# First half's routing and first group's state moved into the second half of the gate scores' pass

## The edit

The gate scores' pass and the first group are woven together. In the second half of the pass ScalarE normalises all four tiles of a group (before: two, and VectorE the other two), and VectorE does the choice of the first half there, and the state, `make_x1` and `make_z` of group 0. TensorE's products for group 0's state stand in the pass as well. The pass uses the PSUM banks from 2 on (banks 6 and 7 once, not in turn). The folding of the weights (`bT`, `skip_w`, `lam_b`, `w13`) goes from VectorE to GpSimd. The first half's pad rows are stored from ScalarE's queue during the pass; the small constants and `x` have another order of loads.

The ranks of the first half are computed before group 0, its slot table in group 0; before, these stood behind group 0 and in group 1. Those of the second half stand within groups 3 and 4, and its slot table is in group 5; before, behind group 3 and in group 4. The matrix of the rank product has 2^17 on its diagonal and -1 below, so that the sum of a row that chose the expert is larger by `PICKED`; the multiplication of the slots by the choice goes, and so does one subtraction in `r_slots`. The choice is taken from the replaced values directly, without the second operand and without transposition. The slots of a half are released in four pieces of eight tiles. The two matmuls by zero ahead of each group's down products go; the first product of a bank starts it in their place.

```diff
+    PICKED = float(2 ** 17 + 1)
+    GONE = -9e29
...
-                    sp.wait_ge(a0_xn_dve, n - 3)
+                    sp.wait_ge(a0_xn_dve, min(n - 3, FIRST))
                     sp.wait_ge(a0_xn_act, n - 3)
                 load_x(n, n % GROUPS)
 
-            for n in range(GROUPS):
...
+            for n in range(6):
                 load_x_a0(n)
...
+            for n in range(6, 11):
+                load_x_a0(n)
...
+            for n in range(11, 14):
                 load_x_a0(n)
...
+            for n in range(14, GROUPS + 4):
+                load_x_a0(n)
 
             sp.wait_ge(routing_consts_made, 1)
-            for k, (lo, hi) in enumerate(((OWN - 1, FIRST_HALF), (FIRST_HALF, LATE_PAIRS_AT))):
-                sp.dma_start(sorted_rows[lo * P:hi * P, :].rearrange("(t p) w -> p t w", p=P),
-                             pad_row.unsqueeze(1).to_broadcast([P, hi - lo, ROW])).then_inc(padded[k], 16)
+            store_pads(sp, 1)
...
+            pool.wait_ge(small_loaded, 16 * SMALL)
+            for c in range(DC):
+                last = nc.gpsimd.tensor_scalar(bT[:, c, :], bT[:, c, :], ssmw_col[:, c:c + 1], None, ALU.mult)
+            last.then_inc(bT_folded, 1)
+            nc.gpsimd.tensor_tensor(skip_w[:, :], skip_w[:, :], ssmw_row, ALU.mult).then_inc(skip_folded, 1)
+            pool.wait_ge(lam_ready, 1)
+            nc.gpsimd.tensor_scalar(lam_b[:, :], lam_b[:, :], lam[:, :], None, ALU.mult).then_inc(lam_spread, 1)
+            pool.wait_ge(consts_loaded, 16 * CONSTS)
+            for c in range(DC):
+                for m in range(2):
+                    nc.gpsimd.tensor_scalar(w13[:, m, c, :], w13[:, m, c, :], ffnw_col[:, c:c + 1], None, ALU.mult)
+                last = nc.gpsimd.tensor_scalar(w13_last[:, c, :], w13_last[:, c, :], ffnw_col[:, c:c + 1], None, ALU.mult)
+            last.then_inc(w13_folded, 1)
+
             for half in range(HALVES):
                 pool.wait_ge(padded[half], 16)
-                pool.wait_ge(routing_done, half + 1)
                 for t in range(HT):
+                    if t % SLOT_PIECE == 0:
+                        pool.wait_ge(slots_ready, half * SLOT_PIECES + t // SLOT_PIECE + 1)
...
-                for t in range(GT // 2, GT):
+                for t in range(GT // 2 if g < FIRST else 0, GT):
...
+            def make_scores(half):
+                of_half = slice(half * HW, (half + 1) * HW)
+                act.wait_ge(logits_kept, (half + 1) * FIRST)
+                nc.scalar.activation(scores[:, of_half], logits[:, of_half], ACT.Sigmoid).then_inc(scores_ready, 1)
...
+                if g == 4:
+                    act.wait_ge(routing_consts_made, 1)
+                    store_pads(act, 0)
+                if g == FIRST:
+                    make_scores(0)
+                    act.wait_ge(small_loaded, 16 * SMALL)
+                    nc.scalar.activation(lam[:, :], loglam[:, :], ACT.Sigmoid).then_inc(lam_ready, 1)
+                if g == 10:
+                    xT_copy(0)
+                if g == 14:
+                    rms_z(0)
             a0_keep_logits(GROUPS - 1)
...
+            make_scores(1)
...
-                normalise(rows_of[g // 8][:, g % 8 * GT:(g % 8 + 1) * GT, 0:D], xr[g % 4], g, GT // 2
-                          ).then_inc(a0_xn_dve, 1)
+                if g < FIRST:
+                    normalise(rows_of[g // 8][:, g % 8 * GT:(g % 8 + 1) * GT, 0:D], xr[g % 4], g, GT // 2
+                              ).then_inc(a0_xn_dve, 1)
...
-            def r_select():
+            def r_select(half):
                 step.wait()
-                tt(sel_et.rearrange("p (e t) -> p t e", t=HT), te(repl), te(masked), ALU.not_equal
-                   ).then_inc(sel_et_ready, 1)
-                do(tt(sel, repl, masked, ALU.not_equal))
+                tsc(sel, repl, GONE, None, ALU.is_lt).then_inc(sel_ready, 1)
+                do(nc.vector.scalar_tensor_tensor(picked, repl, GONE, scores[:, half * HW:(half + 1) * HW],
+                                                  ALU.is_lt, ALU.mult))
 
             def r_slots(half, b):
 
                 r = slice(512 * b, 512 * (b + 1))
-                counts, ranks = ps[:, 2 + 2 * b, :], ps[:, 3 + 2 * b, :]
+                at_bank = 4 + 2 * b if half == 0 else 0
+                counts, ranks = ps[:, at_bank, :], ps[:, at_bank + 1, :]
                 dve.wait_ge(ranks_ready, 2 * half + b + 1)
                 do(nc.vector.tensor_tensor_scan(work[:, r], restart_et, counts, 0.0, ALU.mult, ALU.add))
                 do(nc.vector.tensor_copy(ne[:, b * 512 // HT:(b + 1) * 512 // HT],
                                          work[:, r].rearrange("p (e t) -> p e t", t=HT)[:, :, HT - 1]))
-                do(tt(work[:, r], work[:, r], counts, ALU.subtract))
-                step.done(tt(work[:, r], work[:, r], ranks, ALU.add))
-                step.wait()
+                do(tt(work[:, r], work[:, r], ranks, ALU.add))
                 dve.sem_inc(ranks_used, 1)
...
-                do(tt(slot_t, slot_t, sel, ALU.mult))
-                for t in range(HT):
+
+            def r_top_slots(half, j):
+
+                tiles = range(j * SLOT_PIECE, (j + 1) * SLOT_PIECE)
+                for t in tiles:
                     last = nc.vector.max(top_slots[:, t * K:(t + 1) * K], te(slot_t)[:, t, :])
                 do(last)
-                step.done(tsc(slots[:, half * HT:(half + 1) * HT, :].rearrange("p t k -> p (t k)"), top_slots, -1.0,
-                              None, ALU.add))
+                of_piece = slice(j * SLOT_PIECE * K, (j + 1) * SLOT_PIECE * K)
+                tsc(slots[:, half * HT:(half + 1) * HT, :].rearrange("p t k -> p (t k)")[:, of_piece],
+                    top_slots[:, of_piece], -PICKED, None, ALU.add).then_inc(slots_ready, 1)
 
             def r_weights(half):
-                do(tt(te(wt), scores_of(half), te(sel), ALU.mult))
-                do(nc.vector.tensor_reduce(den, te(wt), AX_X, ALU.add))
+                do(nc.vector.tensor_reduce(den, te(picked), AX_X, ALU.add))
...
-                if g == 0:
-                    r_choice(0, s)
-                for half, after in ((0, 1), (1, 4)):
-                    if g == after and s == 0:
-                        r_slot_table(half)
-                        r_weights(half)
-                    if half == 1 and g == after and s == 1:
-                        r_tile_experts()
+                if g == 0 and s == 0:
+                    r_slot_table(0)
+                    r_top_slots(0, 0)
+                elif g == 0 and s == 1:
+                    for j in range(1, SLOT_PIECES):
+                        r_top_slots(0, j)
                 k = (CH * g + s - 12) // 2
                 if 0 <= k < 8 and s % 2 == 0:
                     r_choice(1, k)
-
-            def route_late(g):
-
-                if g in (0, 3):
-                    half = g // 3
-                    r_slots(half, 0)
-                    r_slots(half, 1)
-                    r_bases(half)
+                if g == 3 and s == 3:
+                    r_weights(1)
+                if g == 5 and s == 0:
+                    r_slot_table(1)
+                elif g == 5 and s == 1:
+                    for j in range(SLOT_PIECES):
+                        r_top_slots(1, j)
+                elif g == 5 and s == 2:
+                    r_tile_experts()
+
+            def route_late(g, s):
+
+                if g in (3, 4) and s == 6:
+                    r_slots(1, g - 3)
+                if g == 4 and s == 7:
+                    r_bases(1)
...
+            for g in range(-4, GROUPS - 2):
+                if g + 2 >= 0:
+                    a0_normalise(g + 2)
+                if g + 4 < GROUPS:
+                    a0_stats(g + 4)
+                if g + 2 in (7, 15):
+                    a0_mean_square((g + 2) // 8)
+                if g + 2 == 8:
+                    a0_inverse(0)
+                if g in (8, 9, 10, 11):
+                    r_choice(0, g - 8)
+                if g == 11:
+                    bu_scale(0)
+                    dve.wait_ge(lam_spread, 1)
+                    scan(0)
+                if g == 12:
+                    r_choice(0, 4)
+                    r_choice(0, 5)
+                if g == 13:
+                    r_choice(0, 6)
+                    dve.wait_ge(skip_folded, 1)
+                    make_x1(0)
+            a0_inverse(1)
+            r_choice(0, 7)
             make_z(0)
+            r_weights(0)
+            for b in range(2):
+                r_slots(0, b)
+            r_bases(0)
...
-                cols = sel_et[:, 512 * b:512 * (b + 1)]
-                mm(ps[:, 2 + 2 * b, :], ones_bf[:, :], cols, start=True, stop=True)
-                mm(ps[:, 3 + 2 * b, :], before[:, :], cols, start=True, stop=True).then_inc(ranks_ready, 1)
...
-                    for b in range(2):
-                        mm(ps[:, 6 + b, :], zeros_bf[:, :],
```

(105 more changed lines are left out.)

93 lines of the change are left out of this document (37 added, 56 removed).

## The program it belongs to

```python
xn = layernorm(x)                                   # x: 16 x 512 x 256, flattened to 8192 rows
u  = rmsnorm(xn, ssm_norm_w)                        # branch 1: a linear state, then a gated FFN
h_t = sigmoid(log_lambda) * h_{t-1} + u_t @ B.T     # 64 states, a scan over each 512-row sequence
x1 = xn + h @ C.T + D_skip * u
z  = rmsnorm(x1, ffn_norm_w)
a  = x1 + (silu(z @ w1.T) * (z @ w3.T)) @ w2.T      # 688 hidden columns
scores = sigmoid(xn @ gate_w.T)                     # branch 2: 32 experts in 8 groups of 4
sc = scores + bias                                  # 4 best groups (by the sum of their two best),
tki = top_8(sc masked to those groups)              # then the 8 best experts of each row
w  = 2.5 * scores[tki] / sum(scores[tki])
routed = sum over the 8 of w * (silu(xn @ Wg.T) * (xn @ Wu.T)) @ Wd.T      # 128 inner columns
shared = (silu(xn @ sg.T) * (xn @ su.T)) @ sd.T     # 256 columns
out = x + a + routed + shared
```

## The kernel as it stood

| what | value |
|---|---|
| time, median of 3 runs (lowest to highest) | 1754.75 us (1754.2 to 1756.26) |
| the profiled execution: its own time, its span | 1752.88 us, 1751.1 us |
| busy over the span: PE, DVE, ACT, POOL | 1609.1, 995.7, 625.9, 1031.2 us |
| 20 to 60 us (most of the gate scores' pass), busy in 40 us | DVE 32.50, ACT 33.34, PE 24.70 us |
| end of the gate scores' pass: last logits copied | 63.01 us |
| choice of the first half on VectorE, begin, and end of its last operation | 93.55, 137.48 us |
| slot table of the first half: table, the 32 sorts behind it | 150.00 to 160.43, then 3.08 us |
| weights of the first half, begin, and end of its last operation | 163.85, 168.34 us |
| 320 to 360 us (group 4): PE busy, granted clock | 27.21 us, 0.87 |
| 480 to 520 us: PE busy, granted clock | 16.25 us, 0.73 |

### Profiler output for the unedited kernel

One profiled execution on the slowest core, in us unless ns is written; L12 is line 12 of the kernel. 1 busy time (PEld: TensorE's weight loads), 2 busy tenths in 40 slices (PEclk: granted clock), 3 DMA queues, 4 the chain that ended last, 5 costly groups with the idle time before them and its releaser, 6 DMA issues.

```text
span 1751.1 us, 26654 instructions
## 1 busy us (share of the span) xinstructions
PE 1609.1 (92%) x8042; PEld 1177.4 (67%) x8042; DVE 995.7 (57%) x2866; ACT 625.9 (36%) x1304; POOL 1031.2 (59%) x1042
## 2 busy tenths in 40 slices
PE   4495899799939999999999999999999999999996
PEld 3353455355528888888999999888888655555553
DVE  7588555833314444444555577666666446666665
ACT  6520222022214444444444444444444322222220
POOL 0001777777777777777000377767766277777771
PEclk9797999899969999999999999999999999999998
DMA  5993333236668999999655799999999744433331
GB/s 169 315 326 102 135 126 138 113 131 262 236 241 268 298 294 295 296 297 294 195 179 179 215 294 292 281 299 295 291 292 292 223 123 127 129 116 117 112 113 49
DMA packets 261951, 374.12 MB, mean 214 GB/s; under 512 B 29842, under 2 KB 226482, under 8 KB 261556
## 3 DMA queue, kind: packets, MB, share of 16 engines
q1 hardware_dynamic: 212420, 229.68, 41.7%
q0 software_dynamic: 49152, 142.67, 24.4%
q10 hardware_dynamic: 240, 0.07, 0.0%
HBM read 188.01 MB, written 184.29 MB: 213 GB/s over the span
## 4 chain that ended last, share of the span: by engine, by line
PE 67%; POOL 15%; DVE 9%; issue 5%; DMA 2%; ACT 1%; SPq 1%; DVEq 0%; ACTq 0%; POOLq 0%
PE ps L1468 29%; POOL sorted_rows L593 15%; PE ps L1482 13%; PE ps L1384 10%; PE ps L1456 7%; PE ps L1401 6%; DVE bn L790 1%; DVE big L1140 1%; PE ps L1342 1%; PE ps L1376 1%; DMA parts<-arena 1%; DVE xe L1140 1%; DMA big<-in_x 1%; PE ps L1366 1%; DVE arena L1115 0%
## 5 line engine op out<-in xcount | busy, mean ns | idle before, releaser
L604 POOL DMA_INDIRECT xe<-results,slots x384 | 389.2, 1014 | 325.3 <-DMA results<-arena 181.4
L1468 PE MATMUL ps<-arena 128*128 128x128 f32 (+1 forms) x2928 | 545.4, 334 | 11.0 <-DVE arena L1226 10.3
L1468 PEld LDWEIGHTS ps<-arena 128*128 128x128 f32 x2928 | 431.9, 191 | 99.8 <-ACT arena L740 61.1
L593 POOL DMA_INDIRECT sorted_rows<-big,slots x256 | 262.4, 1025 | 243.8 <-DVEq L985 166.1
L1226 DVE COPY arena<-big 128x512 f32 x366 | 153.3, 440 | 345.8 <-PE ps L1468 294.0
L593 POOL DMA_INDIRECT sorted_rows<-xe,slots x256 | 249.1, 973 | 78.0 <-issue 78.0
L1384 PE MATMUL ps<-arena,w 128*128 128x512 f32 x640 | 288.5, 593 | 0.0
L1482 PE MATMUL ps<-big,arena 128*128 x1088 | 280.0, 380 | 0.3 <-DVE arena L1234 0.3
L711 ACT ACTIVATE arena<-ps 128x512 f32<-128x512 f32 (+1 forms) x128 | 76.4, 597 | 528.1 <-PE ps L1384 485.0
L745 ACT ACTIVATE arena<-ps 128x256 f32<-128x256 f32 x272 | 104.5, 384 | 361.2 <-PE ps L1468 361.2
L1115 DVE TENSOR_TENSOR arena<-arena,ps 128x512 f32<-128x512 f32 x112 | 76.8, 687 | 269.3 <-ACT arena L711 267.7
(11 more groups left out here) (210 smaller groups left out, 1289.1 us busy)
## 6 DMA issues: line engine op xcount, KB each, us to landing
arena<-sorted_rows SPq DMA_DIRECT2D x272, 288.0 KB, 3.8
results<-arena SPq DMA_DIRECT2D x272, 256.0 KB, 3.9
big<-in_x SPq DMA_DIRECT2D x32, 512.0 KB, 5.0
sorted_rows<-big SPq DMA_DIRECT2D x1, 13536.0 KB, 73.5
sorted_rows<-big SPq DMA_DIRECT2D x1, 9216.0 KB, 32.2
xe<-results,slots POOLq DMA_INDIRECT x384, 4.2
out<-xe SPq DMA_DIRECT2D x48, 128.0 KB, 4.2
big<-in_wexp SPq DMA_DIRECT2D x1, 5632.0 KB
```

What stands on the lines that cost most here:

```text
L593: pool.indirect_dma_start(out=sorted_rows[0:(FIRST_HALF if half == 0 else NTILE) * P, :], out_offset=bass.IndirectOffsetOnAxis(ap=slots[:, ...
L604: pool.indirect_dma_start(out=gathered_at[place(i)][:, k, :], out_offset=None, in_=results[0:(FIRST_HALF if half == 0 else NTILE) * P, :], ...
L1468: last = mm(ps[:, 2 + n % 2, (2 * u + s) * P:(2 * u + end) * P], wgu[n % 2][:, s, at_w:at_w + INNER], rT[n % 2][:, (2 * c + s) * P:(2 * c ...
```

## Measured

The edit saved 1.3% of the run time.

| | before | after |
|---|---|---|
| time, median of 4 runs (lowest to highest) | 1755.26 us (1754.2 to 1756.26) | 1731.49 us (1731.28 to 1731.99) |
| ratio, 95% interval | | 0.9865 (0.9848 to 0.9882) |
| profiled execution: its own time, its span | 1752.88, 1751.1 us | 1731.99, 1730.2 us |
| group 0's first product (shared gate and value) | 85.47 us | 118.91 us |
| group 7's first product | 451.34 us | 452.68 us |

The kernel became faster by 1.35%, 23.8 us. A late group is one of groups 8 to 15, behind the expert phase.

The account below looks back on a forecast made before the run. The later of GpSimd's scatters and TensorE's dense groups was taken to set the experts' start: 44 us earlier, plus 4 for zero products, less some 5 for waits, gives 43 us gained; 1712 us predicted, range 1695 to 1733.

Parts of the forecast that it names:

- Two chains meet where the experts begin: Before the experts: GpSimd's scatters and TensorE's dense groups both end earlier, so experts start near 481 us, 44 us earlier.
- the 14.5 us behind the last scatter: Between last scatter and first expert product: the same 14.5 us stays, so scatters ending about 464 allow experts at 478.
- Group 0 starts about 9 us later: Start of the dense groups on TensorE: group 0 begins at 94 us instead of 85.47, with `make_z` estimated at 93 us.
- 5 us for waits between engines: In the fuller pass: some 5 us of waits between engines, taken off the 48 us gain to leave 43.
- The dense groups recover routing time: Dense groups: two stalls of about 10 us, some 10 of 20 us given back by second-half routing; end near 470 to 475.
- The end follows the experts: From the experts' start on: everything follows TensorE and shifts along with the 44 us earlier start.
- The zero products, 4 us in eight late groups: Eight late groups: dropping the zero products, 0.59 us a group, gives back about 4 us.
- The way to slower: Pass shares DMA with 9.2 MB of pads, group 0 held to 150 us, time about 1797 us; slower: chance 0.03.

## Looking back

### Why the prediction was right in direction and gave the change too much

**The main cause of the outcome.** Before the change TensorE stood idle ahead of the expert phase until GpSimd's scatters of the first half had landed and a store behind them was through. The change lets them begin at 138.3 us instead of 169.3, and they end before the dense groups do. That is worth 17.9 us: with the scatters alone held back by 38 us the first expert product returned from 507.51 to 525.41 us, where it was before (525.40), and the kernel took 1749.26 us (one run) beside 1753.77 of the kernel before. Another 2.8 us come from the products by zero in the last groups: put back alone, they brought the late groups from 44.01 us to 44.41 each. With 0.2 us in the expert phase these are the 20.9 us between the two profiled spans; the medians of the times are 23.8 us apart. Forecast were 43 us; the measured 1731.49 us lies inside the stated range, 1.5 us from its slow end. What is missing is the dense groups' part: group 0 started 25 us later than forecast, and the experts 26.5 us later (507.5 instead of 481).

**Two chains meet where the experts begin.** The structure is right: the later chain sets the start. It was forecast that both would end about 44 us earlier, nearly together. The scatters moved nearly so: first one forecast at 122 us, measured 138.3; last one forecast to be issued at about 461 and landed at 464, measured issue 469.9. The dense groups did not move: their last product ended at 495.2 us before and at 496.1 after, and they set the start now.

The forecast read the 14.5 us behind the last scatter as a fixed tail. The trace of the kernel before shows what it was made of:

```profile
495.21 1.29 DVE L1127 TENSOR_TENSOR arena<-arena,ps 128x512 f32<-128x512 f32 x2 [2.19 <-PE ps L1401]
...
510.95 1.97 SPq L479 DMA_DIRECT2D arena<-sorted_rows  x4
...
513.97 0.49 SPq L460 DMA_DIRECT2D parts<-arena  x1
...
523.53 0.60 ACT L740 ACTIVATE arena<-ps 128x512 f32<-128x512 f32 x1 [28.31 <-DMA parts<-arena]
```

Group 7's part was ready at 496.5 us. Its store stood in SyncE's program behind the loads of sorted rows, which wait for the scatters, so it was issued 17.5 us later, took 9.40 us, and ScalarE's first work for the experts waited for it. The two chains did not only meet, they stood in a row. TensorE's transposes of the first sorted rows ended at 515.1 us and ScalarE went on at 523.53; so, as an estimate from these rows, the store put ahead of the row loads would have let the experts of the kernel before begin some 8 us earlier without the rest of the change. No run tried it.

**Group 0 starts about 9 us later.** This is the step that failed. The forecast put `make_z` (the normalised input of group 0's products) at 93 us and group 0's first product at 94; measured were 113.5 and 118.9. The sum had counted the instructions added to VectorE (24 us of choice, 8 of state) and 5 us for waits between engines, but had no term for the transfers that the change moves into the pass: 9.2 MB of pad rows from ScalarE's queue at 30.8 us, and the large weights ahead of the x loads. The DMA share was 1.08 from 35 to 70 us, VectorE waited 17.05 us for one x load, and ScalarE 4.06 us to issue a small store. With the weights alone moved behind the x loads, group 0 began 7.9 us earlier and the kernel took 1722.96 us; with the pads alone moved to SyncE's queue behind them, 14.9 us earlier; with both, at 99.0 us. There `make_z` began at 93.3 us, where the forecast had it, so the sum of VectorE's work was right and 20 of the 25 us are the transfers'. The other 5 are the way from `make_z` to the product: 1 us forecast, 5.4 measured in the changed kernel and 5.7 in that run.

**It would not have been enough to see the pads.** Of the 20 us that group 0 lost to the transfers, no placement that was tried gave back more than 10.1 us at the first expert product: that was the one with only the weights moved. Taking the pads out of the pass did not bring the time down: from SyncE's queue, 1731.24 us, because the next x load and the loads of `rinv_b` stood behind 22.75 MB and group 2 waited for them; from ScalarE's queue late in the pass, 1744.88 us, because ScalarE could not issue its next small store for 27.5 us. The pads have to pass somewhere ahead of the scatters, and each place tried had its price. Whether another place has none was not tried.

**The dense groups recover routing time.** Right, and near in size. The forecast wrote that these groups stall twice by about 10 us for the first half's routing and lose 10 us instead of 20 to the second half's. Against 44.0 us a group, groups 0 and 1 lost 7.1 and 8.0 us and groups 3 to 5 together 9.7. Groups 0 to 6 took 333.8 us, against 365.9 before. Its addition slipped, though: 94, 310.8 us of work, twice 10, 10 and 44.4 give 479 us for the end of the dense groups, not 470 to 475. The gain only made up for the later start.

**The end follows the experts.** Right. From the first expert product to the first full late group it was 902.2 us after and 902.4 before. The forecast had 52 us from group 7's first product to the experts (44.4, and 8 for the store). Where the dense groups ended last, with the zero products out, the first expert product came 54.7 to 54.9 us after group 7's first in all five kernels; so there a microsecond of the dense groups is a microsecond at the start of the experts.

**The zero products, 4 us in eight late groups.** Mis-sized. The forecast took a little less than their busy time of 0.59 us for eight groups; the late groups became 0.39 us shorter each, 2.8 us in the seven behind the first.

**The way to slower.** The forecast's case against itself had the pass share the DMA with the pads. That is the mechanism that cost 20 us at group 0, mis-sized there (group 0 at 150 us, measured 118.9) and without any term in the sum. It also assumed that the groups would go on losing what they lost; against 7 x 44.0 us they lost 26 us, where the kernel before had lost 55.

### What to carry to other kernels

When a change weaves two stages together, write down the bytes of the transfers that move with them, stretch by stretch, beside the busy times of the engines: here VectorE's sum was right to within a microsecond once the transfers were out of the way, and the DMA, which the forecast had no term for, cost 20 of the 25 us. Look for a queue whose engine issues nothing urgent until the large store has passed, and read the issue rows of the small transfers behind it. And where two chains meet, price a gain against the second one: 38.5 us on the last scatter brought 17.9 us, since the dense groups were next. A tail that both chains share is worth opening as well: here it held a store that had been ready for 17.5 us.

### What the runs showed that had not been expected

The issue of a small DMA can hold its engine for long when a large one has gone into the same queue and has not landed. A store of 16 KB from ScalarE took 0.31 us to issue with no large store in its queue, 4.06 us where it came 32 us behind the pad store of 9.2 MB, 11.60 us where it came 17.5 us behind it, and 27.52 us where it came 15 us behind it and SyncE's 13.5 MB were under way beside them. It was the own queue that counted: with all 22.75 MB in SyncE's queue the same store from ScalarE took 0.31 us. What in the queue ran full, the traces do not show. On SyncE's queue one x load behind the 22.75 MB took 59.77 us. The trace of the kernel before already had it:

```profile
65.26 25.08 SPq L444 DMA_DIRECT2D sorted_rows<-big  x2
90.38 42.45 SPq L404 DMA_DIRECT2D big<-in_x  x1
```

There the pads went out 25 us earlier than in the run that put them back into SyncE's queue, and the loads of `rinv_b` behind them were issued at 139 us instead of 179; TensorE began group 2 at 210.03 us.

The Trainium skill, "DMA: Bandwidth & Descriptors", section "Issuing engines are not separate DMA queues", calls the time that a sequencer takes to initiate a DMA usually small beside the transfer; these runs differ, and the measurement decides: behind a large transfer in its own queue the initiation took up to 27.52 us, where the whole store took 3.7 us from issue to landing in the kernel before (median of two).

TensorE's granted clock was 0.50 (1.2 GHz) from 50 to 90 us in the changed kernel, after it had done nothing from 45 to 60 us; eight transposes of the pass took 1.94 us there instead of 1.06. What the lower clock alone cost was not measured.

GpSimd folded a 128 x 640 weight tile in 1.9 us (median) where VectorE had taken 0.55 us, 3.5 times as long. It cost nothing here, since nobody waited for it.
